# Second attention: scores in three f32r products on 64x128 tiles, row 3 of the scores beside the out projection

**Profile.** The page is one execution under the profiler, slowest core; times in us unless marked ns, Lnnn a source line. Parts: engine busy times, 40 slices in busy tenths (PEclk is TensorE's granted clock), DMA queues, the critical chain, the costliest instruction groups (busy, mean ns, idle before and its releaser), DMA issues.

```text
span 679.5 us, 16337 instructions
## 1 busy us (share of the span) xinstructions
PE 641.8 (94%) x4716; PEld 421.5 (62%) x4717; DVE 468.1 (69%) x1756; ACT 417.5 (61%) x1139; POOL 194.0 (29%) x317
## 2 busy tenths in 40 slices
PE   5999999997799999999999799999889999999995
PEld 3666777776575656565656376666656565666653
DVE  5563554456648887777777688888757676767675
ACT  3433443366447676868676666766666777777772
POOL 1054000067010037600000056666667690000000
PEclk9999999999889999999999899999999999999999
DMA  9981111012920001100000011111112100000001
GB/s 297 290 255 52 40 40 46 28 39 81 376 69 2 1 26 52 51 9 0 0 0 0 19 41 47 53 46 49 33 37 55 52 0 0 0 0 0 1 18 46
DMA packets 47857, 38.23 MB, mean 56 GB/s; under 512 B 4867, under 2 KB 41539, under 8 KB 47686
## 3 DMA queue, kind: packets, MB, share of 16 engines
q1 hardware_dynamic: 44310, 31.20, 15.3%
q0 software_dynamic: 3072, 6.30, 3.2%
q10 hardware_dynamic: 432, 0.20, 0.1%
HBM read 25.35 MB, written 12.33 MB: 55 GB/s over the span
## 4 chain that ended last, share of the span: by engine, by line
PE 67%; DVE 14%; issue 7%; ACT 5%; POOL 3%; DMA 2%; DVEq 1%; SPq 0%; POOLq 0%; ACTq 0%
PE bank L400 11%; PE bank L415 11%; PE bank L452 10%; PE bank L352 7%; PE bank L373 5%; PE bank L470 5%; DVE sm L1042 4%; ACT sm L994 3%; PE bank L724 3%; PE bank L711 3%; PE bank L709 2%; POOL xn L1406 2%; PE bank L748 2%; DVE hst L1020 2%; PE bank L738 2%
## 5 line engine op out<-in xcount | busy, mean ns | idle before, releaser
L555 ACT ACTIVATE pr<-sm,nmax 128x128 f32<-128x128 f32 (+3 forms) x272 | 149.9, 552 | 26.9 <-DVE nmax L615 25.7
L615 DVE CUSTOM_DVE_ANT_0 sm<-bank,maskw 128x128 f32<-128x128 f32 (+3 forms) x272 | 121.3, 488 | 16.9 <-issue 13.2
L635 DVE SCALAR_TENSOR_TENSOR resid<-bank,rinv,resid 128x128 f32<-128x128 f32 x272 | 76.4, 344 | 62.5 <-PE bank L470 50.9
L561 ACT ACTIVATE prT<-bank 128x512 f32<-128x512 f32 x100 | 58.3, 583 | 82.5 <-PE bank L415 82.4
L415 PE MATMUL bank<-ident,pr 128*128 128x128 f32 x680 | 97.4, 280 | 5.4 <-DVE prT L430 3.1
L415 PEld LDWEIGHTS bank<-ident,pr 128*128 128x128 f32 x680 | 74.6, 142 | 39.4 <-issue 18.9
L400 PE MATMUL bank<-kT,qT 64*64 64x128 f32 (+3 forms) x1024 | 91.9, 451 | 0.0
L452 PE MATMUL bank<-prT,vv 128*64 128x128 f32 (+3 forms) x512 | 76.0, 439 | 0.0
L724 PE MATMUL bank<-wreg,hT 128*128 x496 | 69.5, 283 | 3.4 <-DVE moe_rows L1052 2.8
L452 PEld LDWEIGHTS bank<-prT,vv 128*64 128x64 f32 x512 | 31.7, 136 | 55.0 <-issue 55.0
L724 PEld LDWEIGHTS bank<-wreg,hT 128*128 128x128 f32 x496 | 60.1, 191 | 8.4 <-issue 5.3
(11 more groups left out here) (199 smaller groups left out, 1073.4 us busy)
## 6 DMA issues: line engine op xcount, KB each, us to landing
moe_rows<-sorted SPq DMA_DIRECT2D x62, 64.0 KB, 1.8
made<-moe_rows SPq DMA_DIRECT2D x62, 64.0 KB, 1.6
sorted<-zeros SPq DMA_DIRECT2D x1, 2560.0 KB, 15.8
wreg<-in_L_ffn_W_dram SPq DMA_DIRECT2D x1, 2048.0 KB, 9.9
wreg<-in_L_ffn_b_dram SPq DMA_DIRECT2D x1, 2048.0 KB, 14.3
wreg<-in_L_ffn_w_gate_dram SPq DMA_DIRECT2D x1, 1792.0 KB, 8.8
wreg<-in_L_ffn_w_up_dram SPq DMA_DIRECT2D x1, 1792.0 KB, 13.0
wreg<-in_L_ffn_w_down_dram SPq DMA_DIRECT2D x7, 256.0 KB, 7.6
```

The costliest lines, as they stand in the source:

```text
L555: nc.scalar.activation(pr[:, par, h, q_off(qt):q_off(qt) + n], sm[:, qt % 2, h, 0:n], ACT.Exp, bias=nmax[:, par, c:c + 1], scale=-1.0, acc ...
L561: copy_turned(A, g, lambda d, s: nc.scalar.activation(d, s, ACT.Copy)).then_inc(A.tc[g], 1)
L615: nc.vector.tensor_tensor_reduce(sm[:, qt % 2, h, 0:n], scores_at(qt, h), maskw[:, T - n:T], A.scale, 3e38, ALU.add, ALU.min, nmax[:, par, ...
L635: ins = nc.vector.scalar_tensor_tensor(t, out_bank(A, h)[:, bass.ts(qt, P)], rinv[:, 2 * qt + h:2 * qt + h + 1], t, ALU.mult, ALU.add)
```

**Starting point.**

| what | value |
|---|---|
| time, median of 3 runs | 687.12 us (686.89 to 687.16) |
| the profiled execution: its time, its span | 681.25 us, 679.5 us |
| TensorE matmuls busy | 641.8 us (94%) |
| VectorE busy | 468.1 us (69%) |
| ScalarE busy | 417.5 us (61%) |
| one unit of the second attention (row 0 of the scores begins at 568.18 and at 579.38 us) | 11.20 us |

**Computes.**

```python
q = jnp.einsum('ntc,hdc->nhtd', x_q, w_q)
k = jnp.einsum('ntc,hdc->nhtd', x_q, w_k)
v = jnp.einsum('ntc,hdc->nhtd', x_q, w_v)
a = jnp.einsum('nhtd,nhsd->nhts', q, k) / math.sqrt(q.shape[3])
a = jnp.where(causal_forbidden[None, None], -jnp.inf, a)
a = jax.nn.softmax(a, axis=3)
y = jnp.einsum('nhts,nhsd->nthd', a, v).reshape(a.shape[0], t, -1)
return y @ w_o
```

**Modification.** Q and K are kept in two f32r parts each: ScalarE copies the high part out of the bank, and VectorE writes the low part, bank less high part. A row of scores is then three products (high by high, high by low, low by high) of each head, summed in the bank, on tiles of 64 rows by 128 columns. There is one buffer of the parts, where Q and K had two. In the second attention row 3 of the scores moves behind the values, the out projection ahead of the projections of Q, K and V, ScalarE's copy of y ahead of the exponentials of row 3, VectorE's addition of the first head ahead of the masks of row 3, and the new low parts stand ahead of the addition of the second head. The first attention has the low parts too.

```diff
--- before.py
+++ after.py
@@ -170,8 +170,7 @@
         pos1 = sb("pos1", [P, 2, NT], I32)
 
 
-        qT = sb("qT", [P, 2, T])
-        kT = sb("kT", [P, 2, T])
+        qk_parts = sb("qk_parts", [P, 2, 2, T], F32R)
         vv = sb("vv", [P, 2, QT, P])
         sm = sb("sm", [P, 2, 2, T])
         pr = sb("pr", [P, 2, 2, PW])
@@ -273,6 +272,7 @@
                 self.pv = sem(f"a{n}_v_projected")
                 self.q = sem(f"a{n}_q_copied")
                 self.k = sem(f"a{n}_k_copied")
+                self.low = sem(f"a{n}_low_parts")
                 self.v = sem(f"a{n}_v_copied")
                 self.s = sem(f"a{n}_scores")
                 self.sm = sem(f"a{n}_masked")
@@ -340,7 +340,7 @@
 
 
 
-        def pe_project(pe, A, u, b, wT, between=None):
+        def pe_project(pe, A, u, b, wT):
 
             t = slice(b * T, (b + 1) * T)
             wv = wT[:, 2, :] if A.H == 1 else stage_v[:, :]
@@ -358,10 +358,8 @@
                 pe.wait_ge(A.sm, A.H * QT * u)
             to_bank(0).then_inc(A.pq, 1)
             to_bank(1).then_inc(A.pk, 1)
-            if between is not None:
-                between()
             if A.H == 1:
-                pe.wait_ge(A.q, u + 1)
+                pe.wait_ge(A.low, 2 * u + 1)
             elif isinstance(u, int) and u == 0:
                 pe.wait_ge(A0.res, B)
             elif isinstance(u, int) and u == 1:
@@ -379,8 +377,7 @@
 
         def pe_scores_wait(pe, A, u, qt):
             if qt == 0:
-                pe.wait_ge(A.q, u + 1)
-                pe.wait_ge(A.k, u + 1)
+                pe.wait_ge(A.low, 2 * u + 2)
             elif qt == 1:
                 if A.H == 1:
                     pe.wait_ge(A.v, u + 1)
@@ -389,16 +386,11 @@
 
         def pe_scores(pe, A, u, par, qt):
             n = (qt + 1) * P
-            if A.H == 1:
-                mm = nc.tensor.matmul(scores_at(qt, 0), qT[:, par, bass.ts(qt, P)], kT[:, par, 0:n], start=True, stop=True)
-            else:
-
-                for half in range(2):
-                    for h in range(2):
-                        d = slice(h * A.DK, (h + 1) * A.DK)
-                        q = slice(qt * P + half * 64, qt * P + half * 64 + 64)
-                        mm = nc.tensor.matmul(scores_at(qt, h)[half * 64:half * 64 + 64, :], qT[d, par, q], kT[d, par, 0:n],
-                                              start=True, stop=True)
+            for k, (q_part, k_part) in enumerate(((0, 0), (0, 1), (1, 0))):
+                for h in range(A.H):
+                    d = slice(h * A.DK, (h + 1) * A.DK)
+                    mm = nc.tensor.matmul(scores_at(qt, h), qk_parts[d, 0, q_part, bass.ts(qt, P)], qk_parts[d, 1, k_part, 0:n],
+                                          start=(k == 0), stop=(k == 2))
             mm.then_inc(A.s, 1)
 
         def pe_turn(pe, A, u, par, g):
@@ -499,7 +491,8 @@
             if lead:
                 if staged is not None:
                     pe.wait_ge(s_stage, staged)
-                pe_project(pe, A, u + 1, nb, wT, between=out)
+                out()
+                pe_project(pe, A, u + 1, nb, wT)
             else:
                 out()
 
@@ -527,22 +520,22 @@
                 turn(3, then=2)
                 scores(2)
                 turn(4, then=3)
-                scores(3)
             if while_copied is not None:
                 while_copied()
             pe_values(pe, A, u, b % 2, lead)
+            if A.H == 2:
+                scores(3)
 
 
         def act_qk(act, A, u, par):
-            for dst, done, sent, col in ((qT, A.pq, A.q, bq_col), (kT, A.pk, A.k, bk_col)):
+            for n, (done, sent, col) in enumerate(((A.pq, A.q, bq_col), (A.pk, A.k, bk_col))):
                 act.wait_ge(done, u + 1)
-                if not isinstance(u, int) or u >= 2:
-                    act.wait_ge(A.s, QT * (u - 1))
-                src = bank[0 if done is A.pq else 1][:, :]
+                if not isinstance(u, int) or u >= 1:
+                    act.wait_ge(A.s, QT * u)
                 if A.H == 1:
-                    ins = nc.scalar.activation(dst[:, par, :], src, ACT.Identity, bias=col[:, :])
+                    ins = nc.scalar.activation(qk_parts[:, n, 0, :], bank[n][:, :], ACT.Identity, bias=col[:, :])
                 else:
-                    ins = nc.scalar.activation(dst[:, par, :], src, ACT.Copy)
+                    ins = nc.scalar.activation(qk_parts[:, n, 0, :], bank[n][:, :], ACT.Copy)
                 ins.then_inc(sent, 1)
 
         def act_exp(act, A, u, par, qt):
@@ -577,20 +570,20 @@
             for g in range(QT):
                 for t in by_act[g]:
                     act_copy_turned(act, A, u, t)
+                if A.H == 2 and g == QT - 1:
+                    act.wait_ge(A.av, u + 1)
+                    act.wait_ge(A.o, u)
+                    nc.scalar.activation(yT[:, :], bank[6][:, :], ACT.Copy).then_inc(A.y, 1)
                 if lead:
                     act_exp(act, A, u + 1, nb % 2, g)
                 if g == 0 and stage_next is not None:
                     act.wait_ge(A.pv, u + 2)
                     act_stage(act, stage_next)
-            if A.H == 2:
-                act.wait_ge(A.av, u + 1)
-                act.wait_ge(A.o, u)
-                nc.scalar.activation(yT[:, :], bank[6][:, :], ACT.Copy).then_inc(A.y, 1)
-                if stage_out is not None:
-                    if isinstance(u, int) and u == 0:
-                        act.wait_ge(s_wo, 16)
-                    nc.scalar.activation(stage_wo[:, :], wo_w[:, bass.ds(stage_out, 1), :].rearrange("p a c -> p (a c)"),
-                                         ACT.Copy).then_inc(s_stage_wo, 1)
+            if stage_out is not None:
+                if isinstance(u, int) and u == 0:
+                    act.wait_ge(s_wo, 16)
+                nc.scalar.activation(stage_wo[:, :], wo_w[:, bass.ds(stage_out, 1), :].rearrange("p a c -> p (a c)"),
+                                     ACT.Copy).then_inc(s_stage_wo, 1)
 
 
         def dve_v(dve, A, u, par):
@@ -604,6 +597,17 @@
                 ins = nc.vector.tensor_copy(vv[:, par, :, :], src)
             ins.then_inc(A.v, 1)
 
+        def dve_low(dve, A, u):
+
+            for n, (sent, col) in enumerate(((A.q, bq_col), (A.k, bk_col))):
+                dve.wait_ge(sent, u + 1)
+                high = qk_parts[:, n, 0, :].bitcast(F32)
+                if A.H == 1:
+                    ins = nc.vector.scalar_tensor_tensor(qk_parts[:, n, 1, :], bank[n][:, :], col[:, :], high, ALU.add, ALU.subtract)
+                else:
+                    ins = nc.vector.tensor_tensor(qk_parts[:, n, 1, :], bank[n][:, :], high, ALU.subtract)
+                ins.then_inc(A.low, 1)
+
         def dve_mask(dve, A, u, par, qt):
             n = (qt + 1) * P
             dve.wait_ge(A.s, QT * u + qt + 1)
@@ -652,6 +656,8 @@
 
             nb = (b + 1) % B
             np_ = nb % 2
+            if lead:
+                dve_low(dve, A, u + 1)
             if A.H == 2 and second is not None:
                 second()
             if lead:
@@ -659,10 +665,10 @@
             for g in range(QT):
                 if g in (0, 2):
                     dve_copy_turned(dve, A, u, g)
+                if A.H == 2 and first is not None and g == QT - 1:
+                    first()
                 if lead:
                     dve_mask(dve, A, u + 1, np_, g)
-            if A.H == 2 and first is not None:
-                first()
             dve_inverse(dve, A, u, b % 2)
             if while_values is not None:
                 while_values()
@@ -670,6 +676,7 @@
                 dve_add(dve, A, u, b)
 
         def dve_lead(dve, A, between=()):
+            dve_low(dve, A, 0)
             dve_v(dve, A, 0, 0)
             for qt in range(QT):
                 dve_mask(dve, A, 0, 0, qt)
```

More of the change, by code:

```diff
@@ L298, in __init__ @@
                     self.g = sem("m0_gate")
+                    self.h = sem("m0_hidden")
                     self.sg = sem("m0_silu")
@@ L301, in __init__ @@
                 self.u = sem(f"m{n}_up")
-                self.h = sem(f"m{n}_hidden")
                 self.ht = sem(f"m{n}_hidden_turned")
```

**Effect.** Change in run time: +15.3%.

The changed kernel takes 790.17 us (785.78 to 797.38, four runs) against 687.0 us. The two medians stand at 1.150 to each other; the ratio on record, which all experiments are compared by, is 1.1531, interval 1.1447 to 1.1616. The profiled execution took 788.57 us with a span of 786.8 us, 107.3 us longer than the span of before. Beside the change that is described, the changed kernel makes one semaphore fewer, in the second layer's experts, where no instruction used it.

The account below looks back on a forecast made before the run. The prediction took a serial loop over the engines as the bound: 12.75 us, with small waits about 12.85, 1.65 over before. Thirty-one units give 51 us, the first attention 2 more: about 740 us, range 722 to 760.

Parts of the forecast that it names:

- The loop: Second attention, from the values through Q and K to the last turns: a serial loop of about 12.85 us a unit.
- 2.31 was put in: The values on TensorE, first term of the second attention's serial pass: 2.31 us a unit.
- The other terms of the sum: Row 3 1.0, masks 1.4, Q and K 1.59, K copied 0.6, low part 0.7, handing over 0.2, VectorE stretch 4.36 us.
- 51 were forecast: Second attention: 1.65 us more a unit, over 31 units 51 us.
- the out projection lies beside the loop: Second attention: the out projection, V and first turns run beside the serial pass and add nothing to its length.
- At most 0.5 us a unit: Scores on TensorE: four passes become three, each product with its own weight load, saving at most 0.5 us a unit.
- the 2 us forecast for the first attention: First attention: the same two VectorE subtractions in four units add 2 us.

**Why the direction was right and the size wrong.**

The prediction said 740 us, 722 to 760, and the kernel takes 790.2: slower as forecast, by 103 us and not by 53.

**The main cause is the new order of the work, on TensorE above all, which turns each unit of the second attention (one pair of heads, one batch) into a serial pass over TensorE, ScalarE and VectorE.** A quiet unit takes 13.16 us where it took 11.20. With the order of before put back and the low parts kept, the kernel took 693.5 us, ratio 1.015; with the new order alone and no low parts 749.1 us, 1.096; with both it is 790.2 us, 1.153. The low parts are free in a quiet unit as long as TensorE is the bound (11.17 to 11.21 us with the order of before) and paid for in the loop: the order alone makes the unit 12.04 to 12.18 us, both together 13.16. The two parts of the order need not act together. With the low parts there, row 3 of the scores behind the values gives 1.107, and the out projection ahead of Q and K gives 1.100. Each lifts the quiet unit to 13.0 to 13.25 us by itself; in the second of these kernels 0.69 us of it is a wait for y, which there is copied behind the exponentials of row 3.

**The loop was foreseen, and nearly its length.** The prediction named it (values, row 3, its masks, Q and K, the copy, the low part, the second head, masks and turns) and summed 12.85 us; 13.16 was measured. The missing 0.3 us is a term left out of the sum. The last turned group is copied by ScalarE behind two exponentials of row 2, and with row 3 no longer between that group's turns and the values, the values wait for it. They take 2.7 us where 2.31 was put in. The other terms of the sum, measured, are off by less and nearly cancel. Excess over 31 units: 31 x 1.96 = 61 us, where 51 were forecast.

**The step that failed was that the out projection lies beside the loop.** The prediction put it at nothing, along with V and the first turns. That holds in a quiet unit. In 8 units the projection waits for the weights of a pair, which ScalarE stages behind the exponentials of row 3, and as it now stands ahead of Q and K, these wait too. TensorE idles 2.7 us there, 8 times; 2.2 us of each are on the path. With the staging moved ahead of the exponentials the kernel took 766.8 us, a ratio 3.0 points lower, some 21 us, the higher clock of that kernel included. The prediction had no term for this. Without this wait the kernel would still be outside the range (1.1229 x 687 = 771 us), so the terms below belong to the miss as well.

**A second thing missing was what a loop without slack makes of rare work on ScalarE.** The kernel before has three table loads of 1.28 us in the last 16 units too. Two of their units stayed at 11.20 us, since TensorE had other work; the third, where VectorE also waits 2.77 us for the experts' work, took 12.28 us. Now they stand on the path: with the staging of the out weights moved ahead, units without a low clock but with a load are 14.44 us, 1.28 more than 13.16. The loop is not even needed for it: with the order of before and the low parts kept, such units take 12.45 and 12.47 us. The Trainium skill, in "ScalarE: Activation LUTs", section "What ACT_TABLE_LOAD costs", gives 1283 ns for the load, which is what the trace has, and about 2.66 us in all with a drain; that total the trace does not bear out, as the path grew by 1.28 us. Units in which ScalarE stages the next pair's Q, K and V weights are 13.70 us, 0.54 more, and cost nothing before.

**The clock was taken as unchanged, and was not.** The mean granted clock fell from 0.989 to 0.959. The changed kernel's busy times by stretch (columns: us; PE, PEld, DVE, ACT, POOL busy; granted clock; DMA share; GB/s) show where: TensorE is idle for 1.8 us up to 674.4 us, behind a table load, and then gets 1.2 of its 2.4 GHz although it is busy without a gap. It idles again ahead of 688.2, for the out weights, and has half its clock behind that too:

```profile
672.00:674.30 2.30, 0.59 (x6) 0.40 (x4) 1.25 (x3) 1.49 (x3) 0.00 (x0) 1.00 0.00 0
674.30:676.40 2.10, 1.63 (x8) 1.13 (x8) 2.10 (x7) 0.00 (x0) 0.00 (x0) 0.69 0.00 0
676.40:682.00 5.60, 5.60 (x31) 4.45 (x30) 2.79 (x16) 3.16 (x10) 0.00 (x0) 0.51 0.00 0
682.00:686.00 4.00, 3.47 (x24) 1.45 (x22) 1.93 (x10) 2.38 (x6) 0.00 (x0) 1.00 0.00 0
686.00:689.70 3.70, 1.52 (x16) 1.30 (x16) 1.10 (x5) 1.72 (x5) 0.00 (x0) 0.87 0.00 0
689.70:692.00 2.30, 2.30 (x7) 1.82 (x6) 0.00 (x0) 0.53 (x1) 0.00 (x0) 0.50 0.00 0
```

Eight turns that take 1.03 us at full clock took 1.90 there, and rows 0 and 1 of the scores 1.58 and not 0.89. The unit lasted 19.65 us, against 16.67 for one of the same kind, table load and out weights included, that kept its clock. With the staging moved, the one such unit that lost its clock (0.80) took 17.00 us and one that kept it 14.44 us. The four runs of the changed kernel agree: 785.8 us at a clock of 0.964, 797.4 us at 0.947. At that rate the 0.030 by which the clock fell would be some 20 us; this is an estimate, and part of it stands in the 21 us of the out weights already. The Trainium skill, "TensorE: Matmul & The Clock Gate", section "HAM oscillation — how this bites in real kernels", tells of a kernel in which TensorE starts cold again behind every wait for a DMA. In this unit the trace agrees, with its 0.51 and 0.50 behind waits for VectorE and ScalarE; in another unit with the same two waits, from 613.35 to 630.02 us, it does not, as the clock stayed at full.

**The f32r products save nearly nothing.** At most 0.5 us a unit was granted to them. Rows 0 and 1 take 0.89 us (before 0.81), row 2 0.74 (0.81), row 3 0.91 (1.02): together 2.54 against 2.64 us, 0.1 us. Rows 0 and 1, the short ones, even got longer; that the weight loads take back what the three products gain is the likeliest reason, and no run isolated it. In the loop this 0.1 us makes no difference.

**The sum, as measured,** goes by the two profiled executions, whose spans differ by 107.3 us. It has 61 us for the quiet loop, 18 for the out weights, 7 x 0.54 = 4 for staging the next pair, 3 table loads of 1.28 = 4, and 2 for all that comes ahead of the second attention's first Q projection (at 179.7 us, before at 177.3). There the first attention's V projection now waits 4.8 us for low parts, but other waits shrank (one for a turned group from 3.07 to 0.95 us), so the 2 us forecast for the first attention were about right. That is 89 of the 107 us. Of the other 18, about 11 lie in eight units whose mean clock was 0.80 to 0.95, and about 5 in the first three units of the second attention, which take 57.3 us and took 44.1; their clock was 0.81 to 0.88, and the products of the router, which stand where the out projection does, now come ahead of Q and K there too. No run isolated these 18 us.

**What to carry to other kernels.**

Before moving a block of work on the busiest engine, write down what it was covering: here row 3 covered the copy of the last turns and let the masks run beside the values, and the out projection covered the copies of Q and K. A pipeline that is bound by one engine hides rare things on the others (staged weights, table loads), and as soon as a unit becomes a loop over all engines they are paid for, with the clock on top (the table load even without the loop, once the low parts stood behind it); so go through the units that are not typical, not only the typical one. Removing one piece from such a loop gains only up to the next path, 0.6 us where the piece was 1.1.

**What the runs showed of the hardware that was not expected.**

- TensorE's granted clock fell to half (0.51) behind an idle stretch of 1.8 us and stayed there through 5.6 us of uninterrupted work. Idle stretches of 1.8 and 2.7 us in another unit of the same run, ending at 617.7 and 628.9 us, left it at full, so one such wait does not decide it. The kernel with the out projection ahead of Q and row 3 ahead of the values, whose waits are mostly 0.4 to 0.75 us, had 0.983 to 0.990 in its four runs, and the changed kernel, as slow in its quiet units, 0.947 to 0.964.
- f32r products with 128 rows of weights and 512 columns come every 0.265 us (six in 1.59 us). On 64x128 tiles, two heads side by side, a row of scores of 512 columns takes 0.91 us for six products, 0.30 us a pair; the rows of 128 and 256 columns together take 0.89 us for twelve, 0.15 us a pair. The time thus halves where the columns fall to three eighths.
